# Scores issued nine steps ahead, and routing gates turned on TensorE before they are stored

### Which function is being tuned?

```python
x = x + attn(layernorm(x), ...)            # x: (4, 1024, 128), 16 heads of 8
x = x + ffn(layernorm(x), ...)

def attn(x, ...):
    xn = layernorm(x) * ln_g + ln_b
    q, k, v = (xn @ W + b).reshape(B, T, 16, 8)
    w = softmax(einsum('bnhd,bmhd->bnmh', q, k) / sqrt(8), axis=2)
    return einsum('bnmh,bmhd->bnhd', w, v)

def ffn(u, ...):                            # 2 shared and 8 routed experts, each 128 -> 512 -> 128 with gelu
    h_s = experts(u, shared).sum(over experts)
    scores = sigmoid(u @ centroids)         # (tokens, 8)
    top, i = top_k(scores, 2)
    gk = top / scores.sum()
    h_r = (gk * routed_experts(u)[i]).sum(over the two)
    return u + h_s + h_r
```

### What does the change do?

The constant LEAD goes from 7 to 9. The gates of each group, 128 tokens on the partitions and 16 columns (8 experts, 2 tiles), are transposed by TensorE into PSUM, copied by ScalarE into a new tile `gT` of 16 partitions and 128 columns behind the gelus of pass 1 and pass 9, and stored from there; before, one store wrote them element by element with the transposed pattern. The reads back are unchanged.

```diff
--- before.py
+++ after.py
@@ -52,7 +52,7 @@
 
 
 
-LEAD = 7
+LEAD = 9
 SLOTS = 2
 PROBS_RING = 3
 MAX_RING = 3
@@ -126,7 +126,7 @@
 EASED = [n for n, (_, _, size) in enumerate(FFN[:LAST]) if size == QUERIES]
 EASED_CHUNK = 1
 
-TURN_AT, SCORE_AT = 4, 5
+TURN_AT, SCORE_AT, GATES_AT = 4, 5, (1, 9)
 
 GATE_PARTS = (slice(0, EARLY - E_SHARED), slice(EARLY - E_SHARED, E_ROUTED))
 
@@ -243,6 +243,7 @@
         gates = sb("gates", [P, GROUPS, E_ROUTED, GTILES], F32)
         share = sb("share", [P, 2, GTILES], F32)
         pairs = sb("pairs", [P, 3, GTILES, E_ROUTED, E_ROUTED], F32)
+        gT = sb("gT", [E_ROUTED * GTILES, GROUPS, P], F32)
         acc = sb("acc", [P, SHARE], F32)
         gated = sb("gated", [P, SHARE], F32)
         outs = sb("outs", [P, OWN, D], F32)
@@ -268,6 +269,7 @@
         q_place, k_places, v_places = bank[2], (bank[3], bank[4]), (bank[5], bank[6])
         build_places = (o_ps, bank[3], bank[4], o_ps, bank[4], bank[5])
         up_ps, y_ps = bank[0:4], bank[4:7]
+        gates_places = (bank[6], misc)
         out_ps = (misc, bank[0], bank[1])
 
 
@@ -335,6 +337,8 @@
         route_step = sem("route_step")
         score_curve = sem("score_curve")
         gates_ready = sem("gates_ready")
+        gt_full = sem("gt_full")
+        gT_ready = sem("gT_ready")
         gates_out = sem("gates_out")
         gate_here = [[sem(f"gate_here{g}{i}") for i in range(len(GATE_PARTS))] for g in range(GROUPS)]
         up_full = sem("up_full")
@@ -423,10 +427,8 @@
 
 
             for g in range(GROUPS):
-                sp.wait_ge(gates_ready, g + 1)
-                with nc.allow_non_contiguous_dma(reason="a gate of each token"):
-                    sp.dma_start(gates_scr[g, :, :].rearrange("r p -> p r"), gates[:, g, :, :].rearrange("p e t -> p (e t)")
-                                 ).then_inc(gates_out, 16)
+                sp.wait_ge(gT_ready, g + 1)
+                sp.dma_start(gates_scr[g, :, :], gT[:, g, :]).then_inc(gates_out, 16)
                 sp.wait_ge(gates_out, 16 * (g + 1))
                 if g == 0:
 
@@ -635,6 +637,9 @@
                              gelu_done, HCH * n + k).then_inc(high_done, 1)
                     if (n, k) == (0, 1):
                         copy_o(QUADS - 1)
+                if n in GATES_AT:
+                    g = GATES_AT.index(n)
+                    held(nc.scalar.copy(gT[:, g, :], gates_places[g][0:E_ROUTED * GTILES, 0:P]), gt_full, g + 1).then_inc(gT_ready, 1)
                 if n == TURN_AT:
                     take_rows()
                 elif n == SCORE_AT:
@@ -1193,6 +1198,11 @@
                     last = turn(place[:, t * P:(t + 1) * P], src[:, t * P:(t + 1) * P], ident[:])
                 return last
 
+            def turn_gates(g):
+                pe.wait_ge(gates_ready, g + 1)
+                turn(gates_places[g][0:E_ROUTED * GTILES, 0:P], gates[:, g, :, :].rearrange("p e t -> p (e t)"), ident[:]
+                     ).then_inc(gt_full, 1)
+
             for n in range(1, len(FFN)):
                 up(n)
                 if n == 1:
@@ -1202,7 +1212,11 @@
 
                     pe.wait_ge(acc_step, WHOLE)
                     turn_out(acc[:, 0:QUERIES], out_ps[0]).then_inc(acc_turned, 1)
+                if n - 1 == GATES_AT[0] + 1:
+                    pe.wait_ge(gT_ready, 1)
                 down(n - 1)
+                if n in GATES_AT:
+                    turn_gates(GATES_AT.index(n))
                 if n == TURN_AT:
                     turn_rows(1, misc).then_inc(rt_full, 1)
                 elif n == SCORE_AT:
```

### What does the profiler show before the change?

How to read it: one execution, slowest core, us unless ns; L and a number is a source line. 1 busy time by engine, 2 the same in 40 slices (tenths; PEclk the granted TensorE clock), 3 DMA queues, 4 the chain that set the end, 5 groups by cost and what they waited for, 6 DMA issues and landing times.

```text
span 241.0 us, 4347 instructions; the slowest of 8 cores (237.3 to 241.0 us)
## 1 busy us (share of the span) xinstructions
PE 180.0 (75%) x1426; PEld 100.2 (42%) x1426; DVE 150.3 (62%) x305; ACT 135.4 (56%) x285; POOL 95.6 (40%) x186
## 2 busy tenths in 40 slices
PE   6499459587699795959598779892039999915995
PEld 2252113122223231312223137792039988803993
DVE  2788719477768494857667346990047785208995
ACT  2277029477667494857577449556004898710880
POOL 7298882837745738482602001010023210004530
PEclk9999959889958798997979799999555998865998
DMA  5998313142340300000000000100340010053001
GB/s 109 303 331 254 86 17 99 45 142 53 83 131 0 92 0 3 0 0 3 2 3 0 0 4 0 1 3 4 41 131 0 4 1 1 0 75 102 0 1 44
DMA packets 22142, 13.07 MB, mean 54 GB/s; under 512 B 13992, under 2 KB 18152, under 8 KB 22120
## 3 DMA queue, kind: packets, MB, share of 16 engines
q1 hardware_dynamic: 21832, 12.80, 21.6%
q10 hardware_dynamic: 288, 0.00, 0.1%
HBM read 10.72 MB, written 2.05 MB: 53 GB/s over the span
## 4 chain that ended last, share of the span: by engine, by line
DMA 26%; PE 22%; DVE 14%; issue 12%; POOL 10%; SPq 8%; ACT 6%; ACTq 0%; DVEq 0%; POOLq 0%
DMA gate_in<-gates_scr 8%; DMA stacks<-mparts 8%; DVE halfmax L742 8%; DMA gates_scr<-gates 7%; PE o_ps L1098 6%; SPq L370 6%; POOL negmax L504 4%; ACT probs L619 4%; DMA picks_in<-picks 3%; PE ring L1082 3%; PE slot L1066 3%; PE ring L1181 2%; PE ring L1183 1%; DVE gated L941 1%; PE ring L1184 1%
## 5 line engine op out<-in xcount | busy, mean ns | idle before, releaser
L742 DVE TENSOR_REDUCE halfmax<-slot 128x2 f32<-128x1024 f32 x64 | 74.8, 1219 | 34.2 <-PE slot L1066 34.2
L619 ACT ACTIVATE probs<-ring 128x512 f32<-128x512 f32 x128 | 69.8, 596 | 46.3 <-PE ring L1082 45.5
L1098 PE MATMUL o_ps<-probs,vst 128*32 128x256 f32 x512 | 47.0, 445 | 3.8 <-ACT probs L619 3.5
L631 ACT ACTIVATE hid<-slot,given 128x256 f32<-128x256 f32 (+1 forms) x68 | 32.5, 516 | 25.0 <-PE slot L1142 24.7
L1082 PE MATMUL ring<-stacks 64*128 64x256 bf16 x256 | 27.9, 300 | 23.8 <-DMA stacks<-mparts 23.8
L918 DVE TENSOR_TENSOR hid_low<-hid,hid_high 128x256 fp32r<-128x256 f32 (+1 forms) x68 | 36.7, 562 | 10.1 <-ACT hid_high L634 9.9
L1181 PE MATMUL ring<-hid_high,w_high 128*128 128x256 f32 (+1 forms) x68 | 23.8, 349 | 22.8 <-DVE hid_low L918 22.7
L528 POOL TENSOR_TENSOR acc<-acc,gated 128x256 f32<-128x256 f32 (+1 forms) x11 | 10.6, 964 | 56.2 <-DVE gated L941 56.2
L504 POOL TENSOR_SCALAR negmax<-halfmax 128x1 f32<-128x1 f32 x64 | 17.1, 288 | 34.7 <-DVE halfmax L742 34.7
L1082 PEld LDWEIGHTS ring<-stacks 64*128 64x128 bf16 x256 | 13.9, 101 | 34.3 <-issue 29.1
L1066 PE MATMUL slot<-stacks 64*128 64x512 bf16 x128 | 27.6, 428 | 0.0
(11 more groups left out here) (145 smaller groups left out, 237.9 us busy)
## 6 DMA issues: line engine op xcount, KB each, us to landing
w_raw<-w SPq DMA_DIRECT2D x20, 256.0 KB, 5.7
stacks<-scr SPq DMA_DIRECT2D x12, 144.0 KB
gate_in<-gates_scr SPq DMA_DIRECT2D x2, 640.0 KB, 10.4
stacks<-mparts SPq DMA_DIRECT2D x62, 0.5 KB, 2.0
picks_in<-picks SPq DMA_DIRECT2D x1, 768.0 KB, 8.1
gate_in<-gates_scr SPq DMA_DIRECT2D x2, 384.0 KB, 10.0
scr<-k_parts SPq DMA_DIRECT2D x1, 576.0 KB, 4.1
x_res<-x SPq DMA_DIRECT2D x2, 256.0 KB, 4.1
```

Source lines behind the costliest of these rows:

```text
L619: held(A(probs[:, u % PROBS_RING, 2 * d + a, :], ring[m % 3][:, :], ACT.Exp, scale=SCALE), s2_full, m + 1).then_inc(exp_done, 1)
L631: held(A(hid[:, n % 2, k, 0:size], up_ps[k][:, 0:size], ACT.Gelu, bias=column("b1", e * HCH + k)), up_full, HCH * n + k + 1).then_inc(gelu ...
L742: held(V.tensor_reduce(halfmax[:, u % MAX_RING, :, tile, of_keys], slots[n % SLOTS][:, :, :], AX.X, ALU.max, negate=True), s1_full, n + 1) ...
L1098: last = mm(o_ps[VCOLS * h:VCOLS * (h + 1), 0:QUERIES], vst[:, c, head, :], probs[:, u % PROBS_RING, c // 2 * 2 + a, at], start=(c == 0), ...
```

### What were the times without the change?

| what | us |
|---|---|
| median of 3 runs (lowest to highest) | 244.55 (243.78 to 245.18) |
| the profiled execution | 242.57 |
| its span on the slowest core | 241.0 |
| TensorE busy | 180.0 (75%) |
| VectorE busy | 150.3 (62%) |
| ScalarE busy | 135.4 (56%) |
| GpSimd busy | 95.6 (40%) |
| mean granted TensorE clock over the cores | 0.853 to 0.873 |

### What was predicted before the run?

Two loops of waiting were taken to bound the kernel: rows of maxima in the attention, returning gates in the experts. Savings of 17 + 6 + 8 = 31 us gave 213 us, between 206 and 224.

### Faster or slower?

New time over old: 0.827, so faster.

| what | before | after |
|---|---|---|
| median (lowest to highest), us | 244.17 (243.63 to 245.18, 4 runs) | 202.06 (202.04 to 202.08, 4 runs) |
| ratio, 95% interval | | 0.827 (0.824 to 0.831) |
| span of the slowest core, us | 241.0 | 200.5 |
| from the start to VectorE's taking of the first group's rows (`rT<-slot`), median of 8 cores | 142.8 | 125.5 |
| from there to the end, median of 8 cores | 96.6 | 73.3 |

By the medians the first part gave 17.3 us and the experts 23.3.

What follows compares the result with a forecast made beforehand.

Steps and rivals of the forecast that it cites:

- 14 for the experts: Experts, VectorE's waits for the returning gates: 6 us saved in the first group and 8 us in the second.
- The attention, 17 us: Attention: two steps more lead save 3 us in each of five pairs of units, and 2 or 3 us ahead.
- the loop: Attention, rows landing to rows landing two units later: last scores leave 3.1 us sooner, eight steps fall from 13.44 to 10.3.
- the floor: Attention, limit near the shortened loop of 10.3 us: VectorE busy for 9.33 us, GpSimd with weight splits needing nearly 10.
- the 2 or 3 us forecast ahead of them: Attention, ahead of the five pairs of units: a further saving of 2 or 3 us, part of the 17.
- The second group of gates, 8 us: Experts, second group: gates stored by 200.5 land near 207.6, about when VectorE wants them; TensorE's hole closes, saving 8 us.
- The first group of gates, 6 us: Experts, first group: the way back starts near 159 instead of 165.13, so TensorE's idle time ends 6 us sooner.
- The strongest way to the other side: Attention: scores far ahead hold TensorE 1.2 us in 16 units; 19 us on, 14 off, 250 us; slower overall had 0.02.

### Why was the prediction wrong: near in the attention, 9 us short in the experts?

The kernel went from 244.2 to 202.1 us, a ratio of 0.827 (0.824 to 0.831). The main cause is that two waits ended, each by its own part of the change: TensorE's for the rows of maxima (24.5 to 3.0 us) and VectorE's for the gates (22.8 to 0). The lead alone took 246.1 to 227.0 us (ratio 0.921), the turned gates alone took 246.1 to 221.6 us (ratio 0.901), and the product of the ratios, 0.830, is the measured whole. The forecast of 213 us (206 to 224) had 17 us for the attention and 14 for the experts; by the medians over the cores the traces show 17.3 and 23.3.

**The attention, 17 us: the loop and the size right, the floor not.** The forecast read a loop: rows of maxima land, TensorE works on to the last scores of the unit two later, then maxima, negation, issue and landing. With seven steps of lead eight steps took 13.4 us, whether the granted clock was 0.87 (TensorE busy 10.45) or, in a run with the gates changed alone, 0.73 (busy 11.6). So the loop set the pace, and not TensorE. Issuing two steps sooner was to bring eight steps to about 10.3 us; they take 10.81, and TensorE's waits for rows fell from 24.5 to 3.0 us (median of the cores). What the forecast did not name is the new limit. It took VectorE's 9.33 us and GpSimd's 10 for the floor, though GpSimd is busy for 8.1 us; in fact TensorE is busy for 10.45 of the 10.81 us, at a granted clock of 0.81, with one step at 1.30 us where full-clock stretches of the kernel before had 1.11. So eight steps gained 2.6 us and not 3; five times that, and the 2 or 3 us forecast ahead of them, would make 15 to 16, and that 17.3 came out so near to 17 is in part luck. With eleven steps of lead the eight steps stay at 10.81 us and the waits for rows are gone; with eight steps of lead the kernel took 209.7 us and waited 9.7 us for rows. The lead pays until the loop is shorter than the work, and nine is all but there: eleven made the first part 1.6 us shorter still.

**The second group of gates, 8 us: right.** The wait of 11.2 us on VectorE is gone, and with it the 7.7 us that TensorE stood idle there on the slowest core.

**The first group of gates, 6 us: the step that failed.** The forecast shortened it by 6 us. The wait was 14.9 us on VectorE, beside which TensorE stood idle for 13.3, and is gone altogether. Two terms of the sum were mis-sized.

- The read back was put in at its old 12.3 us, since its instruction does not change. It takes 5.4 us. The unforecast 6.9 us are the larger part of the error. The cause is contention with the element stores: while other cores still write 4-byte elements to memory, reads beside them are slow. Four things show it. In the kernel before, the core whose store landed after 13 us read in 12.3, and the core whose store landed after 18.8 us read in 5.3, so that both had the gates at about the same time. With the read of the old kernel put off by four small stores of 32 bytes (4.4 to 9.6 us in all) it took 4.1 to 4.5 us on all eight cores. On the four cores whose element store had landed first those small stores were slow themselves (on one of them 4.60 and 2.64 us for the first two and 1.01 for each of the others), though each core had waited for its own element store. And with an element store that nobody reads added to the changed kernel, the store in rows, queued behind it, landed after 13 to 18 us and not 1.4, early readers needed 9.5 to 11 us, the waits for the gates were back at 26.8 us, and the kernel took 230.6 us instead of 202.1. That last run also says that the shape of the store is the cause, and not the place of the transpose.
- The transpose was put behind the second expert, at about 156 us, 4 us after the gates. That was a misreading of TensorE's timeline: the last products ahead of it belong to the first expert and end at 151.7, as the gates come. In the changed kernel TensorE waited 0.2 us for the gates, and the store was issued 0.7 us after the transpose began (137.38 and 138.04). So the gates were back on the chip about 7.7 us after they were computed, where the forecast had 19.5 and the old kernel 25.6. VectorE asked for them 3.7 us after that.

With 6 us forecast of a wait of 14.9, 9 were left; the two errors are worth 11 (6.9 and 4.2), enough to cover them, and neither alone is. On the slowest core the experts went from 98.3 to 72.5 us. The idle times of TensorE that ended, 13.3 and 7.7 us, make 21 of these 25.8. Another 2.8 us are TensorE's busy time there, 70.4 and now 67.6, which fits the granted clock: it was 0.50 from 180 to 186 us, behind the first wait, and is 0.81 or more now. No run holds the clock apart from the waits.

The strongest way to the other side, scores so far ahead that TensorE stands behind VectorE (250 us), did not come. With nine ahead TensorE's waits for a reduction in the attention come to 0.4 us on two cores and to none on the others; VectorE is busy for 9.8 of 10.8 us.

The Trainium skill, page DMA: Bandwidth & Descriptors, section Specifications, states that transfers under 512 bytes are done by read-modify-write and do not reach line rate. This case agrees: 8 KB in 2,048 elements of 4 bytes took 13 to 19 us, the same 8 KB in 16 rows of 512 bytes 1.4 us; that it is the read-modify-write that takes the time no run here shows. The same page, section Latency and other measured facts, gives an HBM access latency of 0.2 us on average and 2 us at high load; that load from small writes of other cores slows a read agrees with the 12.3 against 5.4 us here, though the run shows times of whole transfers and no latency of one access. On the granted clock of 0.81, the Trainium skill's page TensorE: Matmul & The Clock Gate, section Seeing it yourself, names a state of 13/16 of full clock under dense load of a die; the windows of this case agree, with 0.81 from 76 to 177 us and 0.99 behind it.

What stays open: why the first part with eight steps of lead is longer by 9.3 us when its waits for rows are longer by only 6.7; slower steps behind each wait are the likely rest (on the slowest core one early stretch of eight steps had TensorE busy for 11.8 us and not 10.45, with granted clock 0.50 behind the wait), and no run isolates them. Whether the small writes hold up the memory or something on the way to it that cores share was not tried either, nor which cores disturb which. The runs with the extra element store and with the read put off were each timed once; their argument rests on the traces.

### What carries over to other kernels?

Before a wait on a transfer is priced by its old duration, look at what else is on its way at the time, on the other cores too: a small store in 4-byte elements cost its own 13 to 19 us and up to 7 us more on the read behind it, and one transpose with a copy, 0.7 us, removed both. Lead in a software pipeline (work issued steps ahead of its use) pays while the loop through the slowest hand-over is longer than the work of its period, and little beyond: from seven to nine steps the first part became 17.3 us shorter, from nine to eleven 1.6. The sign of such a loop is a period that stays the same at another granted clock. In an all-core program compare the same transfer on several cores: that the slow reads belonged to the cores whose own store had landed early was in the first trace.

### What did the runs show of the hardware?

- Element stores of eight cores delay what goes to or from memory beside them: stores of 8 KB landed after 11 to 19 us depending on the core and the run, reads of 640 KB issued early beside them took up to 12.5 us, and with no element store about 4.0 to 6.5 us in the first group.
- Four awaited stores of 32 bytes to DRAM took 4.4 us in a row where nothing disturbed them, 1.1 us each. Beside element stores of other cores the first took up to 4.66 us, and the four up to 9.6.
- With TensorE nearly always busy the granted clock (1.00 is the level of 2.4 GHz, 0.50 that of 1.2) stood at 0.81, between the levels, for 100 us (76 to 177), also in single slices of 1 us; in the kernel before, with its waits, stretches at full clock alternated with stretches at half (1.00 in 53 to 66 us, 0.50 in 180 to 186). TensorE's total busy time hardly changed, 180.0 and 181.8 us.
